# Expert rows of a mixture of experts added into the output by accumulating scatters, instead of stored as parts and combined at the end

## The diff under test

The kernel stores `x_tok`, chunk by chunk, to the output while the attention stage runs, and zeros to 128 spare output rows behind the tokens. Each slot's result is then scattered straight into the output with an add. Two accumulating scatters that hold the same token must not be under way together, so scatter s waits for scatter s - 2 always, and for scatter s - 1 where slot s begins a new expert or lies beyond the last one in use. This second wait is a wait on a semaphore against a register, whose value GpSimd loads one slot ahead from a table `landed_by` that VectorE writes: 16 higher where s - 1 must have landed, else a value that scatter s - 3 already reached. `parts`, its read-back, the two additions per chunk and the stores at the end are gone.

```diff
@@ build @@
-    parts = nc.dram_tensor("parts", ((T + (1 + SLOTS) * P) * K, D), F32).ap()
-    part_tiles = parts[0:T * K, :].rearrange("(n p k) d -> p n (k d)", p=P, k=K)
...
-        scattered = [sem(f"scattered{r}") for r in range(RING)]
+        scattered = [sem(f"scattered{r}") for r in range(2)]
@@ sync @@
             sp.dma_start(token_rows[T:T + P, :], zero_rows[:]).then_inc(x2_stored, 16)
+            sp.dma_start(out[T:T + P, :], zero_rows[:, 0:D]).then_inc(x2_stored, 16)
...
+                sp.wait_ge(x2_ready, c + 1)
+                sp.dma_start(out_rows[:, c * NT:(c + 1) * NT, :], x_tok[:, c * NT:(c + 1) * NT, :]).then_inc(x2_stored, 16)
                 sp.wait_ge(x2n_ready, c + 1)
                 sp.wait_ge(weights_ready, c + 1)
...
-            for r in range(RING):
-                sp.wait_ge(scattered[r], 16 * len(range(r, SLOTS, RING)))
-            for c, ts in enumerate(CHUNKS):
-                sp.dma_start(both[:, ts].rearrange("p n k d -> p n (k d)"), part_tiles[:, ts, :]).then_inc(parts_loaded[c], 16)
-            for c, ts in enumerate(CHUNKS):
-                sp.wait_ge(combined, c + 1)
-                sp.dma_start(out_rows[:, ts, :], x_tok[:, ts, :]).then_inc(out_stored, 16)
-            sp.wait_ge(out_stored, 16 * NC)
+            for r in range(2):
+                sp.wait_ge(scattered[r], 16 * len(range(r, SLOTS, 2)))
@@ gpsimd @@
-            pool.wait_ge(x2_stored, 16)
+            pool.wait_ge(x2_stored, 16 * (NC + 2))
+            landed = {}
...
+            def load_order(s, i, r):
+                if s == 3:
+                    pool.wait_ge(order_ready, 1)
+                if s >= 3:
+                    low = 16 * ((s - 1) // 2)
+                    landed[s] = nc.gpsimd.value_load(landed_by[0:1, s:s + 1], min_val=low, max_val=low + 16)
+
             def scatter(s, i, r):
-                if s == 0:
-                    pool.wait_ge(parts_placed, 1)
+                if s >= 2:
+                    pool.wait_ge(scattered[s % 2], 16 * (s // 2))
+                if s >= 3:
+                    pool.wait_ge(scattered[(s - 1) % 2], landed.pop(s))
+                elif s:
+                    pool.wait_ge(scattered[(s - 1) % 2], 16 * ((s - 1) // 2 + 1))
                 pool.wait_ge(y_ready, s + 1)
-                nc.gpsimd.indirect_dma_start(out=parts[:, :], out_offset=bass.IndirectOffsetOnAxis(ap=slot_meta[:, s, 2:3].bitcast(U32), axis=0),
-                                             in_=y[r], in_offset=None).then_inc(scattered[r], 16)
-
-            tile_steps(-5, SLOTS - 1, [(5, gather), (0, scatter)])
+                nc.gpsimd.indirect_dma_start(out=out[:, :], out_offset=bass.IndirectOffsetOnAxis(ap=slot_meta[:, s, 0:1].bitcast(U32), axis=0),
+                                             in_=y[r], in_offset=None, compute_op=ALU.add).then_inc(scattered[s % 2], 16)
+
+            tile_steps(-5, SLOTS - 1, [(5, gather), (1, load_order), (0, scatter)])
@@ scalar, y_out @@
-                    act.wait_ge(scattered[r], 16 * i)
+                    act.wait_ge(scattered[s % 2], 16 * ((s - RING) // 2 + 1))
@@ vector @@
-            link(nc.vector.scalar_tensor_tensor(out=unused, in0=iota[:, 0:SLOTS], scalar=float(K * P), in1=empty, op0=ALU.mult, op1=ALU.mult))
-            link(nc.vector.scalar_tensor_tensor(out=second, in0=slot_meta[:, :, 0], scalar=float(K), in1=second, op0=ALU.mult, op1=ALU.add))
-            nc.vector.tensor_tensor(slot_meta[:, :, 2], second, unused, ALU.add).then_inc(parts_placed, 1)
+
+            slots = iota[0:1, 0:SLOTS]
+            begins, beyond, pairs = empty[0:1], from_part[0:1], token[0:1].bitcast(I32)
+            nc.vector.tensor_scalar(beyond, slots, need_upto[0:1, E - 1:E], None, ALU.is_gt)
+            link(nc.vector.tensor_tensor(passed, need_upto[0:1].rearrange("p (a e) -> p a e", a=1).to_broadcast([1, SLOTS, E]),
+                                         slots.rearrange("p (s a) -> p s a", a=1).to_broadcast([1, SLOTS, E]), ALU.is_equal))
+            link(nc.vector.tensor_reduce(begins, passed, AX.X, ALU.max))
+            link(nc.vector.tensor_tensor(begins, begins, beyond, ALU.max))
+            link(nc.vector.tensor_scalar(begins, begins, 16.0, None, ALU.mult))
+            link(nc.vector.tensor_scalar(pairs, slots, 1.0, 0.0, ALU.subtract, ALU.max))
+            link(nc.vector.tensor_scalar(pairs, pairs, 1, 4, ALU.arith_shift_right, ALU.arith_shift_left))
+            nc.vector.tensor_tensor(landed_by[:], pairs, begins, ALU.add).then_inc(order_ready, 1)
...
-            for c, ts in enumerate(CHUNKS):
-                dve.wait_ge(parts_loaded[c], 16)
-                nc.vector.tensor_tensor(x_tok[:, ts, :], x_tok[:, ts, :], both[:, ts, 0, :], ALU.add).then_inc(first_added, 1)
-                dve.wait_ge(first_added, c + 1)
-                nc.vector.tensor_tensor(x_tok[:, ts, :], x_tok[:, ts, :], both[:, ts, 1, :], ALU.add).then_inc(combined, 1)
@@ kernel @@
-    out = nc.dram_tensor("out_y", (tokens, P), F32, kind="ExternalOutput").ap()
+    out = nc.dram_tensor("out_y", (tokens + P, P), F32, kind="ExternalOutput").ap()
...
-    return r.results[0]["out_y"].reshape(a["x"].shape)
+    return r.results[0]["out_y"][:tokens].reshape(a["x"].shape)
```

More of the change, by code:

```diff
@@ L39, in build @@
     x_rows = x.rearrange("b l d -> (b l) d").rearrange("(n p) d -> p n d", p=P)
-    out_rows = out.rearrange("(n p) d -> p n d", p=P)
+    out_rows = out[0:T, :].rearrange("(n p) d -> p n d", p=P)
     K = 2
@@ L102, in build @@
         prod, = share(products, [(P, 3, CH)])
-        upto, ahead, passed, empty, from_tile, from_part, second, token, unused = share(
-            products, [(P, E, TILES), (P, E, TILES), (1, SLOTS, E)] + [(P, SLOTS)] * 6)
+        upto, ahead, passed, empty, from_tile, from_part, second, token = share(
+            products, [(P, E, TILES), (P, E, TILES), (1, SLOTS, E)] + [(P, SLOTS)] * 5)
         values = sb("values", [P, 4 * CH])
@@ L179, in build @@
         tile_hot = hots[:, PH:PH + K * TILES * 2 * SLOTS].rearrange("p (n a s) -> p n a s", a=2, s=SLOTS)
-        slot_meta = sb("slot_meta", [P, SLOTS, 3], I32)
-        both = attn_mem[:, 0:TILES * K * D].rearrange("p (n k d) -> p n k d", k=K, d=D)
+        slot_meta = sb("slot_meta", [P, SLOTS, 2], I32)
         expert_f = sb("expert_f", [1, SLOTS])
         expert_of = sb("expert_of", [1, SLOTS], I32)
+        landed_by = sb("landed_by", [1, SLOTS], I32)
         zero_rows = sb("zero_rows", [P, ROW])
@@ L278, in build @@
         y_ready = sem("y_ready")
[L279 to L283, removed]
+        order_ready = sem("order_ready")
         first = [(ident[:], ident_in), *((wqkv[:, j, :], w) for j, w in enumerate((wqT, wkT, wvT)))]
```

## What the kernel has to compute

```python
def _L0_ffn_ref(hidden_states, gate_w, gate_b, w1, w3, w2):
    ...
    logits = x @ gate_w + gate_b
    probs = jax.nn.softmax(logits.astype(jnp.float32), axis=-1)
    top_w, top_idx = jax.lax.top_k(probs, TOP_K)
    top_w = top_w / jnp.sum(top_w, axis=-1, keepdims=True)
    combine = jnp.zeros((T, NUM_EXPERTS), jnp.float32)
    combine = combine.at[jnp.arange(T)[:, None], top_idx].set(top_w)
    ...
    h = jax.nn.silu(jnp.einsum('td,edf->tef', x, w1)) * jnp.einsum('td,edf->tef', x, w3)
    out_e = jnp.einsum('tef,efd->ted', h, w2)
    out = jnp.einsum('ted,te->td', out_e, combine)
    return out.reshape(B, S, D)
x = L0_attn_x
x = x + _L0_attn_ref(_layernorm(x, axis=-1), ...)
x = x + _L0_ffn_ref(_layernorm(x, axis=-1), ...)
return x
```

## Baseline

| | before |
|---|---|
| time, median of 3 (lowest, highest) | 496.52 us (495.94, 497.07) |
| the profiled execution: its time, its span | 496.71 us, 494.8 us |
| PE busy | 385.2 us (78%) |
| DVE busy | 327.7 us (66%) |
| POOL busy | 292.5 us (59%) |
| ACT busy | 199.5 us (40%) |
| scatters to `parts` (L471), 71 | 70.0 us, 985 ns each |
| gathers (L464), 71 | 69.2 us, 975 ns each |
| HBM read, written | 19.06 MB, 8.95 MB |

### Profiler output for the unedited kernel

One profiled execution on the slowest core, in us unless ns is written; L12 is line 12 of the kernel. 1 busy time (PEld: TensorE's weight loads), 2 busy tenths in 40 slices (PEclk: granted clock), 3 DMA queues, 4 the chain that ended last, 5 costly groups with the idle time before them and its releaser, 6 DMA issues.

```text
span 494.8 us, 7711 instructions
## 1 busy us (share of the span) xinstructions
PE 385.2 (78%) x2097; PEld 298.6 (60%) x2097; DVE 327.7 (66%) x917; ACT 199.5 (40%) x408; POOL 292.5 (59%) x296
## 2 busy tenths in 40 slices
PE   1698898978776766774155999999999999999900
PEld 1453464636453535553044888888988988888800
DVE  3567989898999997974886445544544544445335
ACT  3735431632303131212471555555555555555500
POOL 2254887875667674650485566666666667676410
PEclk9978998997979897766566999999999999999965
DMA  9362100002020202000001111111111111111169
GB/s 228 84 178 85 42 23 21 1 0 65 0 65 1 64 0 65 23 22 22 22 2 32 34 49 50 45 49 48 50 45 49 49 45 51 44 49 49 32 201 320
DMA packets 26951, 28.51 MB, mean 58 GB/s; under 512 B 3552, under 2 KB 21344, under 8 KB 26912
## 3 DMA queue, kind: packets, MB, share of 16 engines
q1 hardware_dynamic: 21520, 17.75, 12.4%
q0 software_dynamic: 4544, 9.39, 6.9%
q10 hardware_dynamic: 848, 0.89, 0.7%
HBM read 19.06 MB, written 8.95 MB: 57 GB/s over the span
## 4 chain that ended last, share of the span: by engine, by line
PE 51%; DVE 31%; issue 7%; DMA 5%; ACT 2%; POOL 1%; SPq 1%; ACTq 0%; DVEq 0%; POOLq 0%
PE ps_att L1119 13%; PE ps_fw L1110 6%; DVE values L796 5%; PE ps_proj L1101 3%; DVE products L714 3%; PE ps_proj L1102 3%; PE ps_proj L1103 3%; PE ps_exp L1101 3%; PE ps_exp L1103 3%; PE ps_exp L1102 3%; PE ps_att L1033 3%; DVE attn_mem L878 2%; DVE chosen L771 2%; PE ps_tr L1086 2%; DMA attn_mem<-parts 2%
## 5 line engine op out<-in xcount | busy, mean ns | idle before, releaser
L471 POOL DMA_INDIRECT parts<-values,slot_meta x71 | 70.0, 985 | 48.9 <-ACT values L619 48.0
L464 POOL DMA_INDIRECT xn_mem<-token_rows,slot_meta x71 | 69.2, 975 | 27.3 <-issue 21.0
L929 DVE TENSOR_TENSOR soft_b<-soft_a,ps_exp 128x512 f32<-128x512 f32 x71 | 48.9, 688 | 52.1 <-ACT soft_a L606 47.4
L1119 PE MATMUL ps_att<-w_sb,hidT 128*128 x568 | 75.2, 275 | 0.6 <-ACT values L619 0.5
L1119 PEld LDWEIGHTS ps_att<-w_sb,hidT 128*128 128x128 f32 x568 | 69.0, 192 | 0.9 <-issue 0.9
L981 PE MATMUL ps_score<-products,heads 128*112 128x512 f32 x112 | 59.9, 630 | 9.6 <-DVE products L714 9.6
L606 ACT ACTIVATE soft_a<-ps_proj 128x512 f32<-128x512 f32 x71 | 42.4, 597 | 43.7 <-PE ps_proj L1103 43.7
L427 POOL TENSOR_TENSOR values<-values 128x512 f32<-128x512 f32 x32 | 45.6, 1427 | 22.6 <-DVE values L796 21.4
L612 ACT COPY hidT<-ps_fw 128x512 f32<-128x512 f32 x71 | 41.5, 585 | 37.0 <-PE ps_fw L1110 36.9
L909 DVE CAST hi_mem<-ps_tr 128x128 fp32r<-128x128 f32 x71 | 20.7, 291 | 49.7 <-PE ps_tr L1086 49.7
L1033 PEld LDWEIGHTS ps_att<-wo_sb,values 128*128 128x128 f32 x192 | 32.2, 258 | 28.2 <-DVE values L796 20.7
(11 more groups left out here) (149 smaller groups left out, 791.7 us busy)
## 6 DMA issues: line engine op xcount, KB each, us to landing
w_raw_mem<-in_w SPq DMA_DIRECT2D x16, 256.0 KB, 3.6
attn_mem<-parts SPq DMA_DIRECT2D x8, 512.0 KB, 7.4
token_rows<-x2n SPq DMA_DIRECT2D x8, 260.0 KB, 3.4
x_tok<-in_x SPq DMA_DIRECT2D x8, 256.0 KB, 6.0
out_y<-x_tok SPq DMA_DIRECT2D x8, 256.0 KB, 5.3
xn_mem<-token_rows,slot_meta POOLq DMA_INDIRECT x71, 2.6
parts<-values,slot_meta POOLq DMA_INDIRECT x71, 2.3
w_raw_mem<-in_conn ACTq DMA_DIRECT2D x1, 504.9 KB, 8.0
```

Source lines behind the costliest of these rows:

```text
L464: nc.gpsimd.indirect_dma_start(out=xg[r], out_offset=None, in_=token_rows[:, :], in_offset=bass.IndirectOffsetOnAxis(ap=slot_meta[:, s, 0: ...
L471: nc.gpsimd.indirect_dma_start(out=parts[:, :], out_offset=bass.IndirectOffsetOnAxis(ap=slot_meta[:, s, 2:3].bitcast(U32), axis=0), in_=y[ ...
L929: nc.vector.tensor_tensor(hid[:, r % 2, :], sil[:, r % 2, :], ps_up[r % 2][:], ALU.mult).then_inc(hid_ready, 1)
L1119: last = nc.tensor.matmul(ps_y[:, 0:D], hidT[:, r % 2, j * P:(j + 1) * P], w2_sb[:, bass.ds(e, 1), j, :].rearrange("p a d -> p (a d)"), st ...
```

## Measured

The kernel now needs 4.8% more time.

The changed kernel takes 519.88 us (median of 4, 518.93 to 525.53) where the kernel before, with the runs beside it, takes 496.79 us: a ratio of 1.0484 with a 95% interval of 1.0405 to 1.0564. It is slower by 23 us. The forecast was 482.5 us.

A forecast was written before the change was run, and what follows sets the result against it. Bounds: TensorE's pace in the expert stage, 2.83 us per slot, then a serial tail. Terms: -19.9 (tail) + 0.9 (VectorE) + 5 (chained end) = -14 us, so 482.5 us, range 478 to 493.

The forecast's parts named there:

- the serial tail after the last scatter: End of kernel: parts read back, added and stored from 473.9 to 494.8 us; removing these 20.9 us leaves about 1.
- a register load and more waits would fit into POOL's gaps: Expert stage, per slot: POOL's gaps of 0.57 and 0.30 us hold about 0.3 us of slack, expected to take them.
- the landing of an accumulating scatter: Scatters into the output: an add also reads its target, so an estimated 3.3 us to landing instead of 2.23.
- The sum: Whole kernel: -19.9 for the tail, +0.9 for VectorE, +5 for the end, together -14 us, so 482.5 us.
- the load and the waits exceed POOL's slack: Expert stage: 0.3 us over slack in each of 71 slots, 21 us back, about 503 us; slower was given 0.13.
- the waits in the stage would be harmless: Expert stage: each scatter waits for the one two slots back, 5.66 us earlier, few for the last; no cost.
- two slots in a chain: End of stage: last two empty slots some 3.6 us apart instead of 1.67, so the end comes 5 us later.
- 1 us of closing: End of kernel: about 1 us remains of the removed 20.9 us tail, which leaves a gain of 19.9.
- The VectorE term: Before the first gathered tile is split: eight small operations for three, about 2.4 us against 1.60 idle; about 0.9 shows.
- the forecast span: Whole kernel: the span ending at 494.8 us before the change, less the predicted 14 us.

## Review

### Why the prediction was wrong

**What was right.** The prediction, 482.5 us, said that the serial tail after the last scatter (read back, add, store) would go. It went: from the last scatter to the end of the span it took 23.1 us before and 6.8 us after. It said that a register load and more waits would fit into POOL's gaps: with a plain store in place of the add, and all of them kept, the scatter took 985 ns and the kernel 486.8 us, 2% faster than before, some 2.5 us of that only because the expert stage happened to start earlier. Its estimate for the landing of an accumulating scatter, 3.3 us, is what was measured where the scatters added into rows of their own and needed no order.

**The main cause, and the step that failed.** The sum priced the accumulating scatter by its landing only and left POOL's own time for it at the 0.98 us of a plain one. The add makes the instruction itself longer: 1586 ns against 985 ns on POOL. In the stage POOL needs, per slot, one scatter, one gather and two gaps of 0.30 us. That was 0.98 + 0.97 + 0.60 = 2.55 us under TensorE's 2.83 us, a slack of 0.28 us. With the add it is 1.59 + 0.99 + 0.60 = 3.18 us, and POOL, not TensorE, sets the pace. Over the 63 slots between the start and the end of the stage that is 63 x 0.355 = 22.4 us, which outweighs the tail that was removed. Four runs show it (the last three in one execution each; what they show is read mainly from the distances between scatters):

- With the add undone and everything else kept, the kernel took 486.8 us instead of 519.9.
- With only the add put into the kernel before, where nothing waits for a scatter's landing but the reuse of its buffer eight slots later and the end, the period went from 2.83 to 3.18 us and the time from 497.0 to 526.4 us, 5.0 us of it in two single intervals. (Its read-back took the same bytes in the same pattern from the weights.)
- With every other gather left out of the changed kernel, which frees POOL and leaves the adds and their order as they are, the same 63 slots took 18.2 us less.
- With the gathers issued two slots earlier, the period stayed at 3.18 us, so it is not that each gather is issued too late.

The prediction had put "the load and the waits exceed POOL's slack" as its strongest way to the other side, with 21 us: the slack and its price were right, the thing that overran it was another.

The Trainium skill, in "DMA: Bandwidth & Descriptors", section "SWDGE vs HWDGE vs iDMA", says that for a DMA issued from GpSimd, software on that engine computes the descriptors. That agrees with a cost that falls on POOL and not only on the transfer: 112 more packets for each accumulating scatter go with 0.60 us more of POOL at the same number of bytes. That the packets are the reason for the 0.60 us is inferred; no run varied the one without the other.

**The order inside the stage was not harmless.** The prediction held that the waits in the stage would be harmless, as a scatter waits for the one two slots back and few wait for the last one. Those few cost 7.1 us at the seven changes of expert, 0.8 to 1.4 us each. The first two slots, where the code always waits for the scatter just before, took another 4.3 us; without the order they took 1.3 us more than before, by the longer period alone. Two things were missed. From a scatter to the next one that must wait for its landing it takes 4.0 us in the chain at the end, not the landing time of 3.3 us: the restart costs 0.7 us more, as it does with plain stores (3.0 against 2.3). And once POOL has no slack, no wait is made good. (The very first of these distances was 5.4 us; why it was longer is open.) A gather five slots ahead also has less to spare than it sounds. Here are POOL's first gather behind a scatter in the kernel before, and the turn of that slot's tile on PE, from the timeline; that scatter started at 275.09 us:

```profile
276.39 0.97 POOL L464 DMA_INDIRECT xn_mem<-token_rows,slot_meta  x1 [0.30 <-issue]
...
279.38 0.27 PE L1086 MATMUL ps_tr<-ident,xn_mem 128*128 128x128 f32 x1
```

With 2.6 us to landing the gather arrives at 279.0, and TensorE wants it at 279.4, 12.2 us before that slot's own scatter: 0.4 us of slack. An add makes the scatter ahead of the gather 0.6 us longer. By these rows, as an estimate, a gather behind an add lands 1.59 + 0.30 + 2.6 = 4.5 us after that scatter's start, where TensorE wanted it after 4.3. So even with every other gather left out, and POOL no longer full, TensorE still waited for gathers, and the middle of the stage stayed 13.4 us above 63 slots at 2.83 us. With the order taken out altogether (adds into rows of their own), the kernel took 503.2 us instead of 519.9.

**The end was too cheap.** The prediction had two slots in a chain, 3.6 us apart. Four were chained, 4.0 us apart; the last scatter came 6.8 us later for it, where the sum had 3.9 us. From the last scatter to the end it allowed 3.3 us of landing and 1 us of closing; it was 6.8 us. With a plain store in place of the add it was 4.9 us, 2.3 of them landing, so that some 2.6 us follow the landing of a GpSimd scatter even there, against 1 us after the last ordinary store in the kernel before. What fills them was not looked into.

**The VectorE term was too dear.** The eight small operations for the table were to cost 0.9 us at the start of the stage. The last of them started 0.15 us before the first cast, which came 4.1 us after the first gather instead of 3.7, and the first scatter came 13.5 us after the first gather, as before. The term was also added up too high: two at 0.73 us and six at 0.25, less the three removed (0.21 to 0.25 us each), are 2.2 to 2.3 us and not 2.4, which would have left 0.6 to 0.7 us.

**The account.** From the forecast span (494.8 - 14 = 480.8 us) to the measured 517.3 us it is 36.5 us. The terms, rounded one by one: POOL's period 22.4, changes of expert 7.1, first two slots 4.3, chain at the end 2.9, landing and closing 2.5, disturbances 0.7, VectorE -0.8, an earlier start of the stage, not put down to the change, -2.5. They add up to 36.6 us.

### What to carry to other kernels

Price a DMA issued from GpSimd twice, by its time on the issuing engine and by its landing; a different kind of DMA (here an add instead of a store) can change the first by more than half, 0.60 us on 0.98, with the same bytes. Where an off-path engine has only 0.28 us of slack per iteration, every 0.1 us beyond it costs all the iterations, here 71, and may outweigh a serial tail of 20 us that is removed once. Lead counted in slots is worth what it is in time between the landing and the use, and lead hides latency only: with the gathers two slots earlier, the period stayed at 3.18 us.

### What the runs showed of the hardware that I had not expected

- An indirect scatter of 128 rows of 512 B took 1586 ns of GpSimd with an add and 985 ns without, and 112 more packets on its queue.
- An indirect gather of 64 rows took 946 ns of GpSimd and one of 128 rows 997 ns in the changed kernel (975 in the kernel before), so that halving the rows took only 5% off POOL's price.
- In the chain at the end, a scatter that waits for the one before starts 3.9 to 4.1 us after it when both add, and 3.0 to 3.2 us when both store. From issue to landing an adding one takes 3.3 us and a plain one 2.3 us.
- The load of a register from a table and two more waits per scatter did not show in POOL's gaps, which stayed at 0.30 us. The Trainium skill ("DMA: Bandwidth & Descriptors", section "Rules for kernel authors") says that an accumulating DMA reads its target and writes it later with nothing held in between, and asks for a wait on the earlier one's semaphore; with rows of their own for all scatters, and so without those waits, it took 19.3 us less than in the changed kernel from the first scatter to the last (2.1 of them disturbances in the trace of the changed kernel). No run here left the order out on shared rows.
